# A two-layer graph network on one core: queries spread by fp32 matmuls from an fp32 table, and the closing steps of a layer put in another order

## The chip, the cores and the metric

One Trainium2 chip, one of its cores. The metric is the device time of one execution of the whole program in microseconds. A core has TensorE (PE, with its weight loads shown as PEld), VectorE (DVE), ScalarE (ACT), GpSimd (POOL) and SyncE (SP); each runs its own list of instructions in order and waits on semaphores. DMA transfers are issued from the queues of SP, ACT and POOL.

## The reference

A graph transformer with 12,500 nodes, 200,000 edges sorted by target, 64 features in 4 heads, and two layers:

```python
h = jnp.maximum(_layernorm(x, axis=-1), 0.0)
for l in range(L):                                  # L = 2
    Qh, Kh, Vh = h @ wq, h @ wk, h @ wv             # each (n, 4, 16)
    Eh = edge_attr @ we
    s = sum(Kh[src] * Qh[dst] * Eh, axis=-1) / 4
    score = exp(clip(s, -5, 5))
    wV = segment_sum(Vh[src] * score, dst);  Z = segment_sum(score, dst)
    h1 = layer_norm(h + (wV / (Z + 1e-6)) @ wo + bo, g1, be1)
    h  = layer_norm(h1 + relu(h1 @ w1 + b1) @ w2 + b2, g2, be2)
out = x + h
```

## The kernel before, in words

**Start.** The nodes are 98 windows of 128, taken in 7 chunks of 14. For a chunk DVE normalises (`norm_chunk`: the sum at L973, the centred copy at L974, the sum of squares at L979, thirteen small steps on 14 numbers a lane, and the result `c_h` at L984), ACT squares and copies, PE transposes and projects to keys, values and queries (L655), and ACT stages these in `c_kvq` (L827, `stage_chunk`; the memory is that of `kv`, the buffer of the gathers). SP stores the 128 fp32 numbers of keys and values of a node in `kv_table` (L369). DVE then writes each query number as three bf16 numbers whose sum is the fp32 number: the rounded value, the rounded rest, and the rest of that (`split_step_of`, four instructions, L992 to L998). They are woven into the small steps of the next chunks. SP stores the three parts, 384 bytes a node, in `q_table` (L373). At the end DVE checks the indices (L1040 to L1061) and writes a flag (L1063) that every engine waits for.

**Edges.** The edges are 196 groups of 8 tiles of 128. Four groups are a pass, and the four places of a pass are `s` = 0 to 3; the last group has 3 tiles. POOL gathers the keys and values of one tile's source nodes with one indirect DMA (L501), in a ring of four groups: group n waits for `msg_ready` of group n - 4. Every 16th tile is fetched row by row by SP instead (L404). For a group, PE turns the one-hot matrix that DVE built (L608; target within a window of 80 nodes), ACT copies it to `onehot_t` (L782), and PE multiplies it with the 80 rows `q_win` that SP loaded (L418), three bf16 matmuls a tile, summed in PSUM (L625, `spread_query`). PE projects the edge features (L615). DVE multiplies keys, edges and queries and reduces (L1174, L1183, L1187), clips, ACT takes the exponential, DVE forms the messages (L1205), PE sums them by target (`sum_group`, L632 and L636) on top of the carry of the group before, and ACT copies the sum and writes it to `sums` (`write_sums`, L798 and L804). Its `widen_onehot` (L793) makes the fp32 one-hot for that sum.

**Nodes.** Two passes behind, a pass also serves one item of two node windows: SP loads `nsum` (L429), DVE divides (`divide_sums`, L1094 to L1098), PE transposes and projects (L555, L563), DVE normalises (`first_norm`, L1107 to L1116), PE and ACT run the feed-forward part (L571, L576, L581), DVE normalises again (`second_norm`, from L1126), and in layer 0 PE projects the next keys, values and queries (L590, L600), which ACT stages and stores (`store_kv`, L766 and L770), DVE splits (`split_q`) and ACT stores (`store_q`, L774). The norms are 22 dependent steps each, dealt out over the gaps between the instructions of the groups by tables. The last item of a layer has four windows. It needs the sum of the last group, so its steps lie behind all edges, in passes with `edges=False`. Items are called m (first half, this pass) and b = m - 1 (second half).

What sets the order is the program text of each engine; nothing is scheduled. Layer 1's gathers wait for all of layer 0's stores of keys and values (`wait_kv_table`), SP's loads for those of the queries too (`wait_tables`).

## Time and profile before

| | |
|---|---|
| median of 3 runs | 4072.91 us (4071.44 to 4078.04) |
| the profiled execution | 4071.61 us |
| its span in the profile | 4069.7 us |
| mean granted clock of TensorE | 0.68 |
| PE / PEld busy | 65% / 60% |
| DVE busy | 62% |
| ACT busy | 25% |
| POOL busy | 72% |
| moved | 377.21 MB, mean 93 GB/s |

The span is the time from the first to the last instruction of the profiled execution. Busy shares are means over stages with different limits, and the pause between two instructions of an engine does not count as busy. A granted clock of 1.0 is 2.4 GHz, 0.5 is 1.2 GHz.

### The profile page before, as it was taken

The page shows a single profiled execution, that of the slowest core. Times are in us where ns is not written, and L with a number is a line of the kernel's source. Part 1 is how long each engine was busy: PE and PEld are TensorE (multiplying, and loading weights), DVE is VectorE, ACT ScalarE, POOL GpSimd, SP SyncE. Part 2 cuts the span into 40 slices and gives each one's busy share as a digit, 9 for nine tenths or more (in the row PEclk, how much of TensorE's full clock was granted, in tenths as well). Part 3 has the DMA queues.
Part 4 walks back from the last instruction along what each step waited for, and adds up shares of the span by engine and source line. Part 5 has one row for each costly group of instructions (what it writes and reads, how often), then busy time and mean ns, then how long its engine had stood idle before and what let it go on. Part 6 is the DMA issues. An engine that isn't in the chain of part 4 may idle for free.

```text
span 4069.7 us, 102114 instructions
## 1 busy us (share of the span) xinstructions
PE 2629.1 (65%) x24555; PEld 2453.9 (60%) x24555; DVE 2508.9 (62%) x8926; ACT 1008.6 (25%) x2034; POOL 2931.1 (72%) x3091
## 2 busy tenths in 40 slices
PE   5467667676666667766736666666666666666665
PEld 3466666666566666656636665666656666666564
DVE  7366666666666666666635666666666566666665
ACT  4122222222222222222212222222222222222221
POOL 0777777777777777777737777777777777777773
PEclk8666676667766676677656676766676666666766
DMA  5333333333333333333323333333333333333331
GB/s 173 117 93 95 93 92 96 93 93 92 96 93 92 96 91 93 92 96 93 89 67 106 92 88 91 88 88 90 90 89 89 90 89 88 89 90 89 91 89 49
DMA packets 333264, 377.21 MB, mean 93 GB/s; under 512 B 193890, under 2 KB 231907, under 8 KB 332739
## 3 DMA queue, kind: packets, MB, share of 16 engines
q0 software_dynamic: 98496, 201.92, 18.6%
q1 hardware_dynamic: 163204, 148.86, 12.8%
q10 hardware_dynamic: 71168, 23.01, 2.3%
q14 instruction: 374, 3.06, 0.2%
q8 instruction: 22, 0.36, 0.0%
HBM read 332.19 MB, written 41.28 MB: 92 GB/s over the span
## 4 chain that ended last, share of the span: by engine, by line
POOL 69%; issue 23%; DVE 2%; SPq 2%; PE 1%; DMA 1%; POOLq 1%; ACT 0%; DVEq 0%; ACTq 0%
POOL kv L501 69%; SPq L404 1%; DMA sums<-zeros 0%; POOLq L499 0%; SPq L398 0%; POOLq L497 0%; PE acc_bank L636 0%; DMA kv<-kv_table,src_slot 0%; DMA q_table<-c_split 0%; PE hid_bank L576 0%; DMA q_table<-zeros 0%; PE e_bank L655 0%; DVE rstd L961 0%; DVE msg L1205 0%; DVE ssq L960 0%
## 5 line engine op out<-in xcount | busy, mean ns | idle before, releaser
L501 POOL DMA_INDIRECT kv<-kv_table,src_slot x3078 | 2927.2, 951 | 1086.4 <-issue 994.2
L615 PE MATMUL e_bank<-we_sb,attr 128*128 128x128 f32 x3136 | 755.8, 417 | 1305.6 <-DVE prod L1174 655.5
L615 PEld LDWEIGHTS e_bank<-we_sb,attr 128*128 128x128 f32 x3136 | 650.3, 307 | 1365.0 <-DMA attr<-in_edge_attr_t 759.3
L1174 DVE TENSOR_TENSOR prod<-kv,e_bank 128x512 f32<-128x512 f32 (+1 forms) x392 | 266.2, 679 | 1081.0 <-DMA kv<-kv_table,src_slot 1032.2
L636 PE MATMUL acc_bank<-msg,onehot_f 128*80 128x68 f32 x6272 | 840.2, 321 | 35.0 <-ACT onehot_f L793 35.0
L636 PEld LDWEIGHTS acc_bank<-msg,onehot_f 128*80 128x80 f32 x6272 | 813.2, 236 | 35.6 <-ACT onehot_f L793 35.6
L625 PEld LDWEIGHTS q_bank<-q_win,onehot_t 80*128 80x128 bf16 x9408 | 411.2, 113 | 55.1 <-issue 54.8
L787 ACT ACTIVATE msg<-clip 128x32 f32<-128x32 f32 x392 | 89.8, 229 | 1392.4 <-DVE clip L1193 1355.4
L782 ACT COPY onehot_t<-t_bank 80x1024 bf16<-80x1024 bf16 x393 | 394.0, 1003 | 157.1 <-PE t_bank L608 114.0
L625 PE MATMUL q_bank<-q_win,onehot_t 80*128 80x64 bf16 x9408 | 432.9, 212 | 0.0
L793 ACT CAST onehot_f<-onehot 128x640 f32<-128x640 bf16 x392 | 284.0, 725 | 470.4 <-issue 397.4
L1205 DVE TENSOR_TENSOR msg<-kv,msg 128x192 f32<-128x192 f32 (+2 forms) x1176 | 319.6, 326 | 43.1 <-issue 21.6
L1156 DVE TENSOR_TENSOR onehot<-iota_bank,rel 128x640 bf16<-128x640 f32 x394 | 323.7, 822 | 1.1
L1183 DVE TENSOR_TENSOR prod<-prod,q_bank 128x512 f32<-128x512 f32 x392 | 269.2, 687 | 55.2 <-PE q_bank L625 43.7
L608 PE MATMUL t_bank<-ident_b,onehot 128*80 128x128 bf16 x3144 | 284.0, 242 | 6.5 <-DVE onehot L1156 6.4
L1187 DVE TENSOR_REDUCE logit<-prod 128x32 f32<-128x512 f32 x392 | 268.1, 684 | 7.1
L798 ACT COPY carry<-acc_bank 80x68 f32<-80x68 f32 x392 | 82.8, 211 | 725.1 <-PE acc_bank L636 706.3
L608 PEld LDWEIGHTS t_bank<-ident_b,onehot 128*80 128x80 bf16 x3144 | 230.9, 135 | 6.7 <-DVE onehot L1156 6.7
L632 PEld LDWEIGHTS acc_bank<-carry,carry_onehot 80*80 80x80 f32 x784 | 178.1, 249 | 9.5 <-issue 1.3
L632 PE MATMUL acc_bank<-carry,carry_onehot 80*80 80x68 f32 x784 | 174.3, 325 | 0.0
L1126 DVE TENSOR_TENSOR res<-hid_bank,h_b 128x128 f32<-128x128 f32 x94 | 27.4, 291 | 177.6 <-PE hid_bank L581 175.9
L1161 DVE TENSOR_SCALAR carry_onehot<-iota_bank,carry_rel 80x80 f32<-80x80 f32 x393 | 115.5, 294 | 11.2 <-DVE x_all L1138 11.1
(133 smaller groups left out, 2362.6 us busy)
## 6 DMA issues: line engine op xcount, KB each, us to landing
attr<-in_edge_attr_t SPq DMA_DIRECT2D x392, 256.0 KB
sp_kv<-kv_table SPq DMA_DIRECT2D x6144, 0.5 KB
kv<-kv_table,src_slot POOLq DMA_INDIRECT x3078
q_win<-q_table SPq DMA_DIRECT2D x392, 30.0 KB
sums<-carry ACTq DMA_DIRECT2D x392, 21.2 KB
sums<-zeros SPq DMA_DIRECT2D x8, 850.0 KB, 6.8
nsum<-sums SPq DMA_DIRECT2D x94, 68.0 KB
kv_table<-kvq ACTq DMA_DIRECT2D x47, 128.0 KB
```

The costliest lines, as they stand in the source:

```text
L501: nc.gpsimd.indirect_dma_start(out=kv[:, s, t, :], out_offset=None, in_=kv_table[l][:, :], in_offset=bass.IndirectOffsetOnAxis(ap=src_slot ...
L608: last = pe.transpose(t_bank[:, t, :], onehot[:, s % RING, t, :], ident_b[:])
L615: last = pe.matmul(e_bank[:, t::TILES // 2, :], attr[:, s, t * P:(t + 1) * P], we_sb[:, l, :], start=True, stop=True)
L625: last = pe.matmul(q_bank[:, t, :], onehot_t[:, s % 2, t, :], q_win[:, s % 2, k * D:(k + 1) * D], start=(k == 0), stop=(k == 2))
L632: pe.matmul(acc, carry_onehot[:, s % RING, :], carry[:, (s - 1) % 2, :], start=True, stop=False)
L636: last = pe.matmul(acc, onehot_f[:, s % 2, t, :], msg[:, s % 2, t, :], start=False, stop=(t == TILES - 1))
L782: nc.scalar.copy(onehot_t[:, s % 2], t_bank[:]).then_inc(onehot_t_ready, 1)
L793: nc.scalar.copy(onehot_f[:, s % 2], onehot[:, s % RING]).then_inc(onehot_widened, 1)
L1156: v.tensor_tensor(onehot[:, s % RING], iota_ps.unsqueeze(1).to_broadcast([P, TILES, WIN]), rel[:, bass.ds(g, 1), :].rearrange("p a t -> p ...
L1183: v.tensor_tensor(prod[:], prod[:], q_bank[:], ALU.mult).then_inc(query_used, 1)
L1187: v.tensor_reduce(logit[:], prod[:].rearrange("p t (h d) -> p (t h) d", h=H), X, ALU.add)\
L1205: last = v.tensor_tensor(msg[:, s % 2, t0:t1, 0:D].rearrange("p t (h d) -> p t h d", h=H), kv[:, s, t0:t1, D:2 * D].rearrange("p t (h d) - ...
```

## The change

The query table holds plain fp32, 256 bytes a node. A tile's query is spread by one fp32 matmul, and `onehot_t` and `q_win` are fp32. All splits are gone, in the start, in the passes and in the general path for other indices; SP stores the queries in the start right behind keys and values, and ACT does so in the passes (`store_kvq`). Staging the next data now waits for both stores, and POOL's first gather in layer 0 too, since the queries are stored out of the gathers' memory. At the end of a layer, `sum_group` and `write_sums` of the last group come ahead of the other work of the first pass without edges, `divide_sums` comes ahead of `second_norm`, and in the last pass with edges the steps of the norms at `s` = 3 are held back until the last group's messages are formed.

```diff
-        q_table = [nc.dram_tensor(f"q_table{l}", (Q_ROWS, 3 * D), BF16).ap() for l in range(L)]
+        q_table = [nc.dram_tensor(f"q_table{l}", (Q_ROWS, D), F32).ap() for l in range(L)]
-        q_win = sb("q_win", [WIN, 2, 3 * D], BF16)
+        q_win = sb("q_win", [WIN, 2, D])
-        onehot_t = sb("onehot_t", [WIN, 2, TILES, P], BF16)
+        onehot_t = sb("onehot_t", [WIN, 2, TILES, P])
...
-                for half, (w0, w) in enumerate(HALVES):
-                    sp.wait_ge(c_split_ready, done(2 * c + half))
-                    sp.dma_start(window_rows(q_table[0], c * CH + w0, w), c_split[:, w0:w0 + w])\
+                    sp.dma_start(window_rows(q_table[0], c * CH + w0, w), c_kvq[:, w0:w0 + w, 2 * D:3 * D])\
                         .then_inc(c_q_stored[half], 16)
...
-                    for stored in c_kv_stored:
+                    for stored in (*c_kv_stored, *c_q_stored):
                         pool.wait_ge(stored, 16 * (CHUNKS + 1))
...
-                    for k in range(3):
-                        last = pe.matmul(q_bank[:, t, :], onehot_t[:, s % 2, t, :], q_win[:, s % 2, k * D:(k + 1) * D],
-                                         start=(k == 0), stop=(k == 2))
+                    last = pe.matmul(q_bank[:, t, :], onehot_t[:, s % 2, t, :], q_win[:, s % 2, :], start=True, stop=True)
...
+                        if not edges and first:
+                            sum_group(RING - 1, (l + 1) * GROUPS - 1)
...
-                                if not edges and first:
-                                    sum_group(RING - 1, (l + 1) * GROUPS - 1)
...
-            def store_kv(l, j, m, w):
+            def store_kvq(l, j, m, w):
                 act.wait_ge(kvq_projected, done(m))
-                act.wait_ge(q_split_ready, done(m - 1))
                 act.wait_ge(kv_stored, 16 * (m + 1))
+                act.wait_ge(q_stored, 16 * (m + 1))
...
+                act.dma_start(window_rows(q_table[l + 1], j * PAIR, w), kvq[:, 0:w, 2 * D:3 * D]).then_inc(q_stored, 16)
...
-                    act.wait_ge(c_split_ready, done(2 * (c - 1) + half))
                     act.wait_ge(c_kv_stored[half], 16 * (c + 1))
+                    act.wait_ge(c_q_stored[half], 16 * (c + 1))
...
+                        if not edges and first:
+                            write_sums(l, GROUPS - 1, RING - 1, (l + 1) * GROUPS - 1)
...
                         if not edges:
-                            if third:
-                                split_q(q, wq)
+                            if first:
+                                divide_sums(m, w)
                             if second:
                                 second_norm(l, i - LAG - 1, b, wb, range(NORM_STEPS))
                             if first:
-                                divide_sums(m, w)
                                 first_norm(l, i - LAG, m, w, range(NORM_STEPS))
...
-                            def items(gap):
+                            def items(gap, late=False):
+                                if last_pass and s == RING - 1 and not late:
+                                    return
...
+                            if last_pass and s == RING - 1:
+                                for gap in range(8):
+                                    items(gap, late=True)
```

PE at the end of layer 0, from the spread of the last group on. Line 625 is the spread, 608 the turn of the one-hot, 632 and 636 the sum of a group, 590 and 600 the next layer's projection, 571, 576 and 581 the feed-forward part of item b, 555 the transpose of item m's quotient. Before:

```order
L625 MATMUL q_bank<-q_win,onehot_t 128x64 x24
L608 MATMUL t_bank<-ident_b,onehot 80x128 x8
L590 MATMUL nt_bank<-ident,h 64x128 x2
L632 MATMUL acc_bank<-carry,carry_onehot 80x68
L636 MATMUL acc_bank<-msg,onehot_f 80x68 x8
L600 MATMUL no_bank<-wkvq_sb,h_t 128x192 x2
L571 MATMUL nt_bank<-ident,h 64x128 x2
L576 MATMUL hid_bank<-h_t,w_sb 128x256
L632 MATMUL acc_bank<-carry,carry_onehot 80x68
L636 MATMUL acc_bank<-msg,onehot_f 80x68 x8
L581 MATMUL hid_bank<-w_sb,hid 128x64 x2
L555 MATMUL nt_bank<-ident,attn 64x128 x4
```

And now, with the new line numbers (609 is the spread, 615 and 619 the sum, 556, 561 and 566 the feed-forward part):

```order
L609 MATMUL q_bank<-q_win,onehot_t 128x64 x8
L593 MATMUL t_bank<-ident_b,onehot 80x128 x8
L575 MATMUL nt_bank<-ident,h 64x128 x2
L615 MATMUL acc_bank<-carry,carry_onehot 80x68
L619 MATMUL acc_bank<-msg,onehot_f 80x68 x8
L585 MATMUL no_bank<-wkvq_sb,h_t 128x192 x2
L615 MATMUL acc_bank<-carry,carry_onehot 80x68
L619 MATMUL acc_bank<-msg,onehot_f 80x68 x8
L556 MATMUL nt_bank<-ident,h 64x128 x2
L561 MATMUL hid_bank<-h_t,w_sb 128x256
L566 MATMUL hid_bank<-w_sb,hid 128x64 x2
L540 MATMUL nt_bank<-ident,attn 64x128 x4
```

The last group's sum stands two matmul groups earlier, and the spread is 8 matmuls in place of 24.

DVE at the end of layer 1 (layer 0 has the same order): the last steps of item b's second norm, the division (`zrec`, `attn`) and the first step of item m's first norm. Before:

```order
L1084 TENSOR_TENSOR cen<-cen,rstd 128x128
L1086 TENSOR_TENSOR cen<-cen,norm_sb 128x128
L1088 TENSOR_TENSOR sq<-cen,norm_sb 128x128
L1138 TENSOR_TENSOR x_all<-sq,x_all 128x128
L1094 TENSOR_SCALAR zrec<-nsum 128x16
L1096 RECIPROCAL zrec<-zrec 128x16
L1098 TENSOR_TENSOR attn<-nsum,zrec 128x256
L1107 TENSOR_TENSOR res<-no_bank,h_all 128x256
```

And now, where 1047 is the end of item b's first norm and 1057 the start of its second:

```order
L1019 TENSOR_TENSOR h1<-cen,norm_sb 128x128
L1047 TENSOR_TENSOR h1_b<-h1,b2_sb 128x128
L1025 TENSOR_SCALAR zrec<-nsum 128x16
L1027 RECIPROCAL zrec<-zrec 128x16
L1029 TENSOR_TENSOR attn<-nsum,zrec 128x256
L1057 TENSOR_TENSOR res<-hid_bank,h1_b 128x128
L1005 TENSOR_REDUCE tot<-res 128x2
```

The division stood behind the whole second norm, next to the first norm that needs its result; it now stands ahead of the second norm, which lies between the two.

DVE at the end of the start, from the flag on. Before:

```order
L1063 CAST flag<-nt_bank 1x1
L992 CAST c_split<-kv 128x8x64
L994 TENSOR_TENSOR attr<-kv,c_split 128x512
L996 CAST c_split<-attr 128x8x64
L998 TENSOR_TENSOR c_split<-attr,c_split 128x8x64
L992 CAST c_split<-kv 128x6x64
L994 TENSOR_TENSOR attr<-kv,c_split 128x384
L996 CAST c_split<-attr 128x6x64
L998 TENSOR_TENSOR c_split<-attr,c_split 128x6x64
L1223 TENSOR_LOAD flag
```

And now:

```order
L996 CAST flag<-nt_bank 1x1
L1144 TENSOR_LOAD flag
L1144 ISA x2
L1145 COMPARE_AND_BRANCH
L1147 COPY src_slot<-src_all 128x8 x4
```

The eight splits of the last chunk are gone from between the flag and the first index copy, which the first gather waits for.

## Rows read from the trace of the kernel before

**Rows 1.** The page: the chain that ended last, shares of the span by engine.

```profile
POOL 69%; issue 23%; DVE 2%; SPq 2%; PE 1%; DMA 1%; POOLq 1%; ACT 0%; DVEq 0%; ACTq 0%
```

**Rows 2.** The page's costliest groups: the gathers.

```profile
L501 POOL DMA_INDIRECT kv<-kv_table,src_slot x3078 | 2927.2, 951 | 1086.4 <-issue 994.2
```

**Rows 3.** Timeline of POOL: start, duration, work, count, idle time before it.

```profile
95.71 1.11 POOL L501 DMA_INDIRECT kv<-kv_table,src_slot  x1 [91.29 <-DVE src_slot L1226]
...
156.29 0.94 POOL L501 DMA_INDIRECT kv<-kv_table,src_slot  x1 [0.72 <-issue]
...
2086.09 0.94 POOL L501 DMA_INDIRECT kv<-kv_table,src_slot  x1 [56.47 <-issue]
...
4017.13 0.94 POOL L501 DMA_INDIRECT kv<-kv_table,src_slot  x1 [0.30 <-issue]
```

**Rows 4.** Timeline of the start: first and last chunk on DVE, chunk 0's last staging, first stores.

```profile
5.57 1.08 DVE L973 TENSOR_REDUCE c_tot<-x_all 128x14 f32<-128x896 f32 x1
...
12.62 1.09 DVE L984 SCALAR_TENSOR_TENSOR c_h<-c_cen,c_rstd 128x896 f32<-128x896 f32 x1
...
21.35 0.48 ACT L827 COPY kv<-hid_bank 128x384 f32<-128x384 f32 x1 [0.17 <-PE hid_bank L655]
...
23.93 1.09 SPq L369 DMA_DIRECT2D kv_table<-kv  x2
...
77.37 1.09 DVE L984 SCALAR_TENSOR_TENSOR c_h<-c_cen,c_rstd 128x896 f32<-128x896 f32 x1 [0.22 <-DVE c_rstd L961]
```

**Rows 5.** Timeline of the start's end: index cast, check, flag, index copy.

```profile
75.96 1.50 ACT L840 CAST dst_f<-dst_all 128x1568 f32<-128x1568 int32 x1
...
80.74 1.79 DVE L1043 TENSOR_TENSOR rel<-dst_f,base_f 128x1568 f32<-128x1568 f32 x1
...
89.28 0.15 DVE L1063 CAST flag<-nt_bank 1x1 int32<-1x1 f32 x1 [0.37 <-PE nt_bank L661]
...
94.49 0.39 DVE L1226 COPY src_slot<-src_all 128x8 int32<-128x8 int32 x4 [0.94 <-issue]
```

**Rows 6.** The chain of waits: start and length, the start's last query store to its landing.

```profile
93.72 2.51 DMA q_table<-c_split
```

**Rows 7.** Timeline of PE, one group near layer 0's end, at the low clock.

```profile
2018.21 2.04 PE L615 MATMUL e_bank<-we_sb,attr 128*128 128x128 f32 x8 [1.75 <-DVE prod L1174]
...
2021.46 2.34 PE L636 MATMUL acc_bank<-msg,onehot_f 128*80 128x68 f32 x16
2023.60 1.05 PE L563 MATMUL no_bank<-wo_sb,attn_t 65*128 65x64 f32 x4
2024.44 1.49 PE L625 MATMUL q_bank<-q_win,onehot_t 80*128 80x64 bf16 x24
2025.74 1.05 PE L608 MATMUL t_bank<-ident_b,onehot 128*80 128x128 bf16 x8
```

**Rows 8.** Timeline of PE at the high clock: an edge projection and a spread.

```profile
157.70 1.11 PE L615 MATMUL e_bank<-we_sb,attr 128*128 128x128 f32 x8
...
1015.19 0.87 PE L625 MATMUL q_bank<-q_win,onehot_t 80*128 80x64 bf16 x24
```

**Rows 9.** Timeline of layer 0's end: last spread, sum's copy, item b's norm, item m's.

```profile
2032.48 1.49 PE L625 MATMUL q_bank<-q_win,onehot_t 80*128 80x64 bf16 x24
...
2046.61 0.21 ACT L798 COPY carry<-acc_bank 80x68 f32<-80x68 f32 x1 [2.12 <-PE acc_bank L636]
...
2047.45 0.29 DVE L1126 TENSOR_TENSOR res<-hid_bank,h_b 128x128 f32<-128x128 f32 x1 [4.47 <-PE hid_bank L581]
...
2052.88 0.17 DVE L1094 TENSOR_SCALAR zrec<-nsum 128x16 f32<-128x16 f32 x1
...
2057.71 0.42 DVE L1107 TENSOR_TENSOR res<-no_bank,h_all 128x256 f32<-128x256 f32 x1 [3.92 <-PE no_bank L563]
```

**Rows 10.** Busy time by stretch while nsum loads; last columns: PEclk, DMA share, GB/s.

```profile
2050.50:2051.00 0.50, 0.00 (x0) 0.00 (x0) 0.43 (x3) 0.00 (x0) 0.00 (x0) 0.50 0.26 56
```

**Rows 11.** Timeline of layer 1's end: the start of item m's first norm.

```profile
4046.47 0.42 DVE L1107 TENSOR_TENSOR res<-no_bank,h_all 128x256 f32<-128x256 f32 x1 [3.85 <-PE no_bank L563]
```

More of the change, by code:

```diff
@@ L516, in _ @@
                     wait_kv_table(l)
[L517 to L520 removed]
+                    if l > 0:
                         pool.wait_ge(q_stored, 16 * (l * ITEMS + 1))
@@ L851, in _, with one_pass @@
                 for l in range(L):
-                    def one_pass(i, edges=True, first=True, second=True, third=True, start=False, w=PAIR):
+                    def one_pass(i, edges=True, first=True, second=True, start=False, w=PAIR):
                         m = l * ITEMS + i - LAG
-                        b, q = m - 1, m - 2
+                        b = m - 1
                         wb = PAIR if first else w
-                        wq = PAIR if second else w
+                        if not edges and first:
+                            write_sums(l, GROUPS - 1, RING - 1, (l + 1) * GROUPS - 1)
                         for s in range(RING):
@@ L876, in one_pass @@
                                 relu_hidden(l, b, wb)
-                                if not edges and first:
-                                    write_sums(l, GROUPS - 1, RING - 1, (l + 1) * GROUPS - 1)
                             if second and s == 3:
                                 if l + 1 < L:
-                                    store_kv(l, i - LAG - 1, b, wb)
+                                    store_kvq(l, i - LAG - 1, b, wb)
                                 else:
                                     store_out(i - LAG - 1, b, wb)
-                    one_pass(0, first=False, second=False, third=False, start=True)
-                    one_pass(1, first=False, second=False, third=False)
-                    one_pass(2, second=False, third=False)
-                    one_pass(3, third=False)
-                    with act.Fori(LAG + 2, ITERS) as i:
+                    one_pass(0, first=False, second=False, start=True)
+                    one_pass(1, first=False, second=False)
+                    one_pass(2, second=False)
+                    with act.Fori(LAG + 1, ITERS) as i:
                         one_pass(i)
@@ L1230, in _, with one_pass @@
                 for l in range(L):
-                    def one_pass(t, j, edges=True, first=True, second=True, third=True, start=False, last_pass=False,
-                                 w=PAIR):
+                    def one_pass(t, j, edges=True, first=True, second=True, last_pass=False, w=PAIR):
                         i = 4 * t + j
                         m = l * ITEMS + i - LAG
-                        b, q = m - 1, m - 2
+                        b = m - 1
                         wb = PAIR if first else w
-                        wq = PAIR if second else w
-                        third = third and l + 1 < L
                         if not edges:
-                            if third:
-                                split_q(q, wq)
+                            if first:
+                                divide_sums(m, w)
                             if second:
@@ L1289, in _ @@
                     one_pass(QUADS, 2, edges=False, first=False, w=QUAD)
-                    one_pass(QUADS, 3, edges=False, first=False, second=False, w=QUAD)
             with dve.Else():
```

105 lines of the change are left out of this document (16 added, 89 removed).

## The prediction, as it was put on record before the changed kernel ran

> **What bounds the kernel now.** I read the page's chain of work first: 69% of the span is POOL and 23% is "issue", which here is the pause between two gathers [rows 1]. The reader is to see that one kind of instruction carries the span: 3078 gathers of 951 ns, and idle time before them that is nearly all put down to issue [rows 2]. POOL's timeline then says when that stream runs: it starts at 95.71, stops once, with an idle time of 56.47 that ends at 2086.09, and ends at 4017.13 + 0.94 = 4018.07 [rows 3]. So the span has five parts: 95.7 of start, 1933.9 of gathers, 56.5 between the layers, 1932.0 of gathers, 51.6 of drain. The gather parts are 1539 gathers each, 1.256 apart, and can shrink only if a gather becomes cheaper or a wait in them goes. Inside them I looked for waits: a single one stands out in layer 0, 0.72 in place of 0.30 before the gather at 156.29 [rows 3]. The change can therefore gain or lose in the other 203.8 us, or by making some engine slower than POOL's 10.05 a group (8 gathers).
>
> **The steady part: what is removed and added.** Removed are DVE's four splits per item in layer 0 and a third of the bytes of each query window. DVE waits there for gathers, so this is worth nothing on the path. The price is on PE. The spread is 24 bf16 matmuls in 1.49 at the low clock and in 0.87 at the high one [rows 7, 8]. No row has an fp32 spread. The nearest is the projection of the quotients, whose stationary also has 128 columns and whose moving side also has 64: four records in 1.05, each fp32 matmul being two records [rows 7]. Eight matmuls are 16 records, hence 4 x 1.05 less the overlap of the ends, 3.9 to 4.2, at the low clock. At the high clock the edge projection's 8 records take 1.11 [rows 8], so 2.2 for 16. I take 3.9 and 2.2: 1.3 to 2.4 more per group. The cover is PE's idle time. In a dear group [rows 7] all of it ran at the low clock, and PE went from 2018.21 to 2026.79 = 8.6 us; with 2.4 more it is 11.0, over the period of 10.05. But such a group has an item's work in it as well, and PE then runs without a pause, which in these traces goes with the high clock. The delay of one group, about 1 us, ends in the ring of four groups that POOL keeps ahead, some 30 us. I cost it at nothing; without that cover it would be 392 times up to 1 us. ACT's copy of `onehot_t` writes fp32 in place of bf16 from the same 1024 columns; its other copies do both and I cost it at nothing.
>
> The Trainium skill's page "FP8 and Floating Point Precision" (TensorE Precision Notes) has true fp32 as 4 passes through the array. By that the spread would cost 4/3 of three bf16 passes, an estimated 2.0 us at the low clock, and the dear group would end in time; by the rows above it does not.
>
> **The start.** Seven chunks are 12.62 to 77.37 between first and last `c_h` on DVE, 10.8 a chunk [rows 4]. The first norm has no splits in it: from 5.57 to 12.62, and the next begins when `c_h` has ended, 1.0 later, so 8.1 a chunk. ACT allows that, barely: its last staging copy of chunk 0 ends at 21.83 [rows 4], 8.1 after `c_h` ended at 13.71. Six chunks of 8.1 from 12.62 give 61.2. I add two things. SP's first store comes at 23.93 only, since earlier loads hold it [rows 4]; chunk 1's copies now wait for keys, values and queries of chunk 0, four stores in a row, of which one alone takes 2.51 [rows 6]. I take the first two to have landed at 28, against a wish of 25.5, and half of that to be absorbed: 1.3. And ACT's copies wait longer where PE's clock is low; I take 1.7 in all. The last `c_h` then starts at 64.2, 13.2 earlier.
>
> Behind it: before, POOL began 18.34 later (95.71 - 77.37). Now ACT is free 1.1 after that `c_h` starts and casts the indices for 1.5 [rows 5], so the check can begin at 2.7. From there to the flag it is 8.5 as before (89.28 - 80.74). The eight splits between the flag and the index copy go, so the copy starts 1.1 after the flag and POOL 1.2 after the copy (95.71 - 94.49): 13.5. The stores: ACT's last copy ends 9.2 after `c_h` started, plus 0.5 for the cast, SP issues the last query store at about 10.6, it lands at 13.1 and POOL goes some 1.0 later: 14.1. The later one decides; the tables replace the splits as what POOL waits for. 64.2 + 14.1 = 78.3 in place of 95.71: **17.4 saved**. Bounds: 13 if the chunks keep a period of 8.8, 20 if both additions are nothing.
>
> POOL and SP then start together. Before, the stall at 156.29 hung on SP, which started behind POOL and sets the zero fill of `sums`; with that lag gone I take back its 0.4, and as much between the layers: **0.5 saved**.
>
> **The end of layer 0.** The last spread begins at 2032.48 and the copy of the last sum at 2046.61 [rows 9]. Between them stand the messages of the last group, slowed by norm steps woven in (about 1.1 us), the sum of group 194, the next layer's projection and item b's two matmuls, which now come later. New chain: the spread is up to 2.4 longer and ends at about 2035.5, the turn and item b's transpose end at 2036.5, the sum of group 194 at 2038.2 to 2040 (2.34 at the low clock, [rows 7]), ACT copies, writes and widens in 2.0, and the last sum takes 2.8: its copy starts at 2043.0, 3.6 earlier. nsum is in memory at about 2051.1, the end of the last busy stretch of its load [rows 10], 4.5 after the copy; so now at 2047.5. DVE waits for it ahead of item b's second norm: that is the added wait, and behind it stand the second norm and, through it, PE's transposes of item b. The division is 0.9; the second norm, which took 5.4 (2047.45 to 2052.88), then runs from 2048.5 to 2054.0, while PE projects item m in its shade (that took 2053.8 to 2057.7 before). Item m's first norm starts at 2054.0 in place of 2057.71 [rows 9]: **3.7 saved**, bounds 1.8 (all at the low clock) and 4.8 (second norm not delayed at all). What follows up to the last store is unchanged; the last query store no longer waits for four splits.
>
> **The end of layer 1.** No next projection stands between the sums, so the copy of the last sum comes early enough for the division to end at about 4036.2, when item b's second norm started anyway. It ends at 4041.8 and item m's first norm follows, in place of 4046.47 [rows 11]: **4.6 saved**, bounds 2.5 and 5.
>
> **Sum.** 17.4 + 0.5 + 3.7 + 4.6 = 26.2. The profiled execution took 4071.6, so 4045.4; it is 1.3 below the median of the runs shown, 4072.91, on whose scale I say **4046**.
>
> **The rivals.**
>
> Stores and ACT hold the start. ACT now waits for four stores a chunk in place of two and has no slack at a period of 8.1. If PE's low clock or a landing costs 1.2 per chunk, the period is 9.3, and the start gains 7 less: about 10, the total 19, 4054. For it: 8.1 against 8.1. Against it: ACT's waits for a half reach back a whole chunk. It gets 0.15. The page "DMA: Bandwidth & Descriptors" of the Trainium skill (Specifications) has transfers under 512 bytes pay a read-modify-write; by that rule query rows of 256 bytes are no cheaper to store than those of 384, and this rival gains; no row of before tells the two sizes apart, and the 2.51 is of the larger.
>
> The ends gain nothing: DVE waits for nsum ahead of the second norm, and if the last sum is only 1 us earlier (fp32 spread, sum of group 194 and projection all at the low clock), the second norm starts at 2051.0 and item m's at 2056.5. Then both ends give 2 in place of 8.3: 4053. I give it 0.08.
>
> PE becomes the bound, and the kernel is slower. Point of decision: PE's work per group over 10.05 on average, as in the group shown [rows 7] with the longer spread (11.0). If every group were like it, that is 0.95 x 392 = 370 us, and a third of that if only the passes' dear groups are: 4046 + 125 = 4170 at least. For it: nothing in the rows but that group. Against it: the spread already runs at the high clock in other groups [rows 8], and less idle time should mean more of it. 0.04.
>
> The change doesn't show: POOL's start is held by something else, such as SP's row loads. Then 4065 to 4080. 0.03.
>
> **How the numbers follow.** The forecast has 0.70. Its own range is 4039 to 4051. With the first two rivals, 4053 to 4057, 0.93 is covered; uncertainty of each bound takes that to about 0.85 for 4038 to 4057. 0.2% of this kernel is 8 us, about what a measurement tells from no change; every case but the last two is faster by more: faster 0.93, the same 0.03, slower 0.04.
>
> **What would show it.** Right: the last `c_h` near 64, the first gather near 78 with a query store landing about 1 us ahead; gathers still 1.25 apart with no idle time over 0.4; a gap of about 53 between the layers; item m's first norm in layer 1 23 before the end as before, and 24.7 after the start of the last gather in place of 29.3; 16 fp32 records of a spread in 2.2 to 3.9. Wrong: chunks 9 or more apart, POOL idle before gathers inside a layer, or a second norm that starts well after item b's matmuls have ended.

## The result, and the profile after

The changed kernel took 4048.82 us (median of four runs, 4042.43 to 4051.53) beside 4072.47 of the kernel before (four runs): ratio 0.9937, 95% interval 0.992 to 0.9954. The forecast was 4046, with 4038 to 4057. The profiled execution is the slowest of the four, 4051.53, span 4049.7. Later, on other chips, the same kernel took 4044.3 beside 4071.28 and 4051.64 beside 4078.82: both levels moved by 7, the ratio stayed at 0.9935.

The page of the changed kernel: the chain's shares, and the gathers (count, busy time, mean ns, idle time before). To be read beside [rows 1, 2].

```profile
POOL 69%; issue 23%; SPq 2%; PE 2%; DVE 2%; DMA 1%; POOLq 1%; ACT 0%; ACTq 0%; DVEq 0%
...
L489 POOL DMA_INDIRECT kv<-kv_table,src_slot x3078 | 2931.9, 953 | 1067.2 <-issue 1066.3
```

Its timeline of POOL, beside [rows 3]: first and last gather of each layer.

```profile
78.93 1.11 POOL L489 DMA_INDIRECT kv<-kv_table,src_slot  x1 [74.50 <-issue]
...
2012.45 0.95 POOL L489 DMA_INDIRECT kv<-kv_table,src_slot  x1 [0.30 <-issue]
...
2067.36 0.95 POOL L489 DMA_INDIRECT kv<-kv_table,src_slot  x1 [53.96 <-issue]
...
4002.54 0.95 POOL L489 DMA_INDIRECT kv<-kv_table,src_slot  x1 [0.31 <-issue]
```

From these come the five parts of the span. The last two columns are from two more profiles of the same program (experiments below).

| part, us | before | forecast | after | after, 2nd | after, 3rd |
|---|---|---|---|---|---|
| start | 95.7 | 78.3 | 78.9 | 78.6 | 78.4 |
| gathers, layer 0 | 1933.9 | 1933.5 | 1934.5 | 1932.4 | 1934.2 |
| between the layers | 56.5 | 52.7 | 54.0 | 51.2 | 54.0 |
| gathers, layer 1 | 1932.0 | 1932.0 | 1936.1 | 1932.0 | 1935.7 |
| drain | 51.6 | 47.0 | 46.2 | 47.7 | 48.2 |
| span | 4069.7 | 4043.5 | 4049.7 | 4041.9 | 4050.5 |

The start came as forecast to 0.6 us; no gather has an idle time over 0.35 before it inside a layer. The first profile is 6.2 above the forecast's sum, and 5.1 of that stands in the gathers' two stretches, which are 4.7 longer than before. The pauses between gathers are the same in sum (1086.4 - 91.3 - 56.5 = 938.6 us before, 1067.2 - 74.5 - 54.0 = 938.7 after); each gather lasts a little longer. The view of the gathers' line gives the shortest, middle and longest in ns, before and after:

```profile
L501 POOL DMA_INDIRECT kv<-kv_table,src_slot x3078: 940/944/1144, 95.7 to 4017.1; - x193
...
L489 POOL DMA_INDIRECT kv<-kv_table,src_slot x3078: 943/947/1140, 78.9 to 4002.5; - x193
```

The middle one is 3 ns longer. The timeline rounds the two to 0.94 and 0.95, which looks like 10 ns; with 3078 gathers 10 ns would be 31 us, and the busy time grew by 4.7 (2927.2 to 2931.9).

The end of the start, beside [rows 5, 6]: last chunk, index cast, last query store, flag, index copy (timeline), and the landing of that store (chain of waits).

```profile
64.03 1.09 DVE L953 SCALAR_TENSOR_TENSOR c_h<-c_cen,c_rstd 128x896 f32<-128x896 f32 x1 [0.22 <-DVE c_rstd L932]
...
65.23 1.50 ACT L820 CAST dst_f<-dst_all 128x1568 f32<-128x1568 int32 x1
...
73.48 0.91 SPq L361 DMA_DIRECT2D q_table<-kv  x1
...
75.39 0.15 DVE L996 CAST flag<-nt_bank 1x1 int32<-1x1 f32 x1 [0.37 <-PE nt_bank L644]
...
77.26 0.39 DVE L1147 COPY src_slot<-src_all 128x8 int32<-128x8 int32 x4 [1.72 <-issue]
```

```profile
73.48 4.15 DMA q_table<-kv
```

The store lands at 77.63 and POOL goes 1.3 later, 1.67 after the index copy started, where 1.2 was enough before (95.71 - 94.49 in [rows 3, 5]): the landing held POOL by less than 0.5. It takes 4.15 where the 2.51 of [rows 6] was assumed. The busy times by stretch say why (last three columns: PEclk, DMA share, GB/s): from 72 to 77 the DMA engines are full, with keys, values and queries of the last chunk together.

```profile
70.00:72.00 2.00, 2.00 (x7) 0.95 (x5) 1.97 (x2) 1.50 (x4) 0.00 (x0) 1.00 0.09 26
72.00:73.00 1.00, 0.13 (x1) 0.00 (x0) 1.00 (x1) 0.83 (x3) 0.00 (x0) 1.00 0.97 282
...
75.00:76.00 1.00, 0.19 (x2) 0.11 (x2) 0.17 (x2) 0.00 (x0) 0.00 (x0) 0.62 1.00 285
```

The end of layer 0 on the timeline, beside [rows 9]: last spread, copy of the last sum, division, item b's second norm, item m's first norm.

```profile
2016.29 3.61 PE L609 MATMUL q_bank<-q_win,onehot_t 80*128 80x64 f32 x16
...
2028.11 0.21 ACT L778 COPY carry<-acc_bank 80x68 f32<-80x68 f32 x1 [2.11 <-PE acc_bank L619]
...
2032.65 0.17 DVE L1025 TENSOR_SCALAR zrec<-nsum 128x16 f32<-128x16 f32 x1 [5.22 <-DMA nsum<-sums]
...
2033.49 0.28 DVE L1057 TENSOR_TENSOR res<-hid_bank,h_b 128x128 f32<-128x128 f32 x1
...
2038.91 0.42 DVE L1038 TENSOR_TENSOR res<-no_bank,h_all 128x256 f32<-128x256 f32 x1
```

DVE waits 5.22 for nsum, divides, runs the second norm in 5.4, and item m's first norm follows: the forecast order, with its durations (nsum 4.5 after the copy). Only the copy is 14.7 behind the last gather's end (2013.40) and not 13.4.

### The profile page after: what moved, and what is told of

Same layout as the page of the kernel before. It is cut to its first block, busy times and chain, and to the rows that moved or that the text cites. A ratio compares the mean times of both kernels' runs of the same rounds, so it can differ in the third digit from the quotient of the medians.

```text
span 4049.7 us, 95344 instructions
## 1 busy us (share of the span) xinstructions
PE 3071.8 (76%) x21419; PEld 2910.4 (72%) x21419; DVE 2462.7 (61%) x8678; ACT 1025.3 (25%) x2034; POOL 2935.7 (72%) x3091
## 4 chain that ended last, share of the span: by engine, by line
POOL 69%; issue 23%; SPq 2%; PE 2%; DVE 2%; DMA 1%; POOLq 1%; ACT 0%; ACTq 0%; DVEq 0%
POOL kv L489 69%; SPq L392 1%; DMA sums<-zeros 0%; PE acc_bank L619 0%; PE q_bank L609 0%; POOLq L487 0%; SPq L386 0%; POOLq L485 0%; DMA q_table<-kv 0%; PE e_bank L600 0%; DMA q_table<-zeros 0%; DMA kv<-kv_table,src_slot 0%; PE e_bank L638 0%; DMA nsum<-sums 0%; PE hid_bank L561 0%
## 5 line engine op out<-in xcount | busy, mean ns | idle before, releaser
L489 POOL DMA_INDIRECT kv<-kv_table,src_slot x3078 | 2931.9, 953 | 1067.2 <-issue 1066.3
L600 PE MATMUL e_bank<-we_sb,attr 128*128 128x128 f32 x3136 | 735.0, 409 | 864.5 <-DVE prod L1096 483.9
L600 PEld LDWEIGHTS e_bank<-we_sb,attr 128*128 128x128 f32 x3136 | 635.6, 300 | 917.0 <-issue 485.1
L609 PE MATMUL q_bank<-q_win,onehot_t 80*128 80x64 f32 x6272 | 977.0, 322 | 0.0
L609 PEld LDWEIGHTS q_bank<-q_win,onehot_t 80*128 80x128 f32 x6272 | 936.9, 236 | 52.6 <-issue 52.6
L619 PE MATMUL acc_bank<-msg,onehot_f 128*80 128x68 f32 x6272 | 790.0, 308 | 36.1 <-ACT onehot_f L773 36.0
L619 PEld LDWEIGHTS acc_bank<-msg,onehot_f 128*80 128x80 f32 x6272 | 763.2, 223 | 36.8 <-ACT onehot_f L773 36.8
L762 ACT CAST onehot_t<-t_bank 80x1024 f32<-80x1024 bf16 x393 | 396.2, 1008 | 526.1 <-PE t_bank L593 508.5
L593 PE MATMUL t_bank<-ident_b,onehot 128*80 128x128 bf16 x3144 | 295.2, 248 | 3.1 <-DVE onehot L1078 3.1
L593 PEld LDWEIGHTS t_bank<-ident_b,onehot 128*80 128x80 bf16 x3144 | 252.4, 139 | 3.2 <-DVE onehot L1078 3.2
L615 PEld LDWEIGHTS acc_bank<-carry,carry_onehot 80*80 80x80 f32 x784 | 169.5, 238 | 11.1 <-issue 4.2
L1057 DVE TENSOR_TENSOR res<-hid_bank,h_b 128x128 f32<-128x128 f32 x94 | 27.4, 292 | 143.5 <-PE hid_bank L566 142.3
```

Source lines behind the costliest of these rows:

```text
L489: nc.gpsimd.indirect_dma_start(out=kv[:, s, t, :], out_offset=None, in_=kv_table[l][:, :], in_offset=bass.IndirectOffsetOnAxis(ap=src_slot ...
L593: last = pe.transpose(t_bank[:, t, :], onehot[:, s % RING, t, :], ident_b[:])
L600: last = pe.matmul(e_bank[:, t::TILES // 2, :], attr[:, s, t * P:(t + 1) * P], we_sb[:, l, :], start=True, stop=True)
L609: last = pe.matmul(q_bank[:, t, :], onehot_t[:, s % 2, t, :], q_win[:, s % 2, :], start=True, stop=True)
L615: pe.matmul(acc, carry_onehot[:, s % RING, :], carry[:, (s - 1) % 2, :], start=True, stop=False)
L619: last = pe.matmul(acc, onehot_f[:, s % 2, t, :], msg[:, s % 2, t, :], start=False, stop=(t == TILES - 1))
```

## The experiments

Below, "first norm of m" is the start of item m's first norm, measured from the end of its layer's last gather: 28.1 and 28.4 before, 25.5 and 23.2 after.

**Each half alone.** The first kernel is the changed one with the old order at the layers' ends, on all three engines; the second is the kernel before with only the new order. PE's part of the second (ACT's is alike):

```diff
+                        if not edges and first:
+                            sum_group(RING - 1, (l + 1) * GROUPS - 1)
                         for s in range(RING):
@@
                             if second and s == 0:
                                 project_hidden(l, b, wb)
-                                if not edges and first:
-                                    sum_group(RING - 1, (l + 1) * GROUPS - 1)
```

> The changed kernel with the old order at the end of a layer on all three engines, so only the fp32 queries remain. Theory A (the two halves of the change are independent): the start stays at 78.9, and the ends go back to what they were before, plus the longer spread (up to 2.1 us in layer 0, 0.5 in layer 1): gap between the layers 56.5 to 58.6, first gather to start of the layer 1 drain's first norm 29.3 to 30; total 4072.5 - 16.8 + 0 to 3 = 4056 to 4059. Theory B (the ends gain only through the missing splits of DVE): the ends stay at 54.0 and 46.2 and the total at 4049. On the gathers, theory G1 (fp32 work on PE and ACT makes each gather dearer): the sum of a layer's 1539 gathers is 1465 to 1468 us in both layers. Theory G2 (it differs from one execution to the next whatever the kernel): sums anywhere between 1459 and 1468, with the profiled execution's own time following them.

> The kernel before with only the new order at the end of a layer on PE, ACT and DVE; queries still in three bf16 parts. Theory A: the start stays at 95.7, both ends gain at least what they gained in the changed kernel, and more by the shorter spread: gap 51.8 to 54, drain 45 to 46; total 4072.5 - 8 to 11 = 4062 to 4065. Theory B: the ends gain less than 3 together, total 4069 to 4072. Gathers, G1: sums of 1459 to 1462 in both layers, as before; G2: anywhere between 1459 and 1468.

fp32 queries alone: 4054.8 beside 4071.89 (0.996, 0.9946 to 0.9974), 17.1 less. The order alone: 4061.63 beside the same (0.9974, 0.9963 to 0.9984), 10.3 less. Theory A: 27.4 in sum, against 27.0 for both together in the second measurement. At the two ends the order alone gains 5.3 and 5.1, where the changed kernel gains 2.6 and 5.2 in its first profile. That is PE's clock and not the shorter bf16 spread: both last spreads of this profile ran at the high clock (0.86), and the changed kernel's ends come as early where its spread did (22.8 with a spread of 2.03, 23.2 with one of 1.95, against 22.8 and 23.3 here). First norm of m, layer 0, with fp32 alone (last gather ends at 2012.40):

```profile
2029.59 0.21 ACT L778 COPY carry<-acc_bank 80x68 f32<-80x68 f32 x1 [2.12 <-PE acc_bank L619]
...
2040.70 0.42 DVE L1038 TENSOR_TENSOR res<-no_bank,h_all 128x256 f32<-128x256 f32 x1 [3.92 <-PE no_bank L548]
```

and with the order alone (2030.99):

```profile
2043.07 0.21 ACT L798 COPY carry<-acc_bank 80x68 f32<-80x68 f32 x1 [2.11 <-PE acc_bank L636]
...
2053.77 0.42 DVE L1107 TENSOR_TENSOR res<-no_bank,h_all 128x256 f32<-128x256 f32 x1
```

28.3 and 22.8. The pages give the 3078 gathers 2926.7 us with fp32 alone and 2926.3 with the order alone, no more than the 2927.2 before: G1, that fp32 work makes gathers dearer, falls. The new order has three parts, the early sum, the early division, and the norm steps held back at `s` = 3. The last was never run by itself, so how much of the sum's advance is its doing is not shown.

**Only the division back.**

```diff
                         if not edges:
-                            if first:
-                                divide_sums(m, w)
                             if second:
                                 second_norm(l, i - LAG - 1, b, wb, range(NORM_STEPS))
                             if first:
+                                divide_sums(m, w)
                                 first_norm(l, i - LAG, m, w, range(NORM_STEPS))
```

> The changed kernel with only DVE's part of the end's order undone: item b's second norm again stands ahead of the division, the last sum and its write stay early. Theory D (the place of the division carries the gain, since the second norm can start no sooner than nsum lands): item m's first norm comes 4.3 later in layer 0 and 5 to 6 later in layer 1; total 4049 + 9 to 10 = 4058 to 4059, so the early sum alone is worth almost nothing. Rival (DVE waits for nsum 5.2 and 3.2 us anyway, and the second norm fits into that wait): first norm of item m within 1 us of the changed kernel in both layers, total 4049 to 4051. Gathers: G1 sums of 1465 to 1468; G2 anywhere between 1459 and 1468.

4054.32 (0.9958, 0.9944 to 0.9971), within 0.5 of the kernel with the whole old order. First norm of m comes at 29.4 and 27.7, 3.9 and 4.5 later than in the changed kernel's first profile, where the last sum's copy stands at the same 14.7 and 12.3; 4.3 and 5 to 6 were expected. Layer 0, last gather's end at 2009.72:

```profile
2024.40 0.21 ACT L778 COPY carry<-acc_bank 80x68 f32<-80x68 f32 x1 [2.11 <-PE acc_bank L619]
2028.86 0.29 DVE L1057 TENSOR_TENSOR res<-hid_bank,h_b 128x128 f32<-128x128 f32 x1 [5.15 <-PE hid_bank L566]
2034.28 0.17 DVE L1025 TENSOR_SCALAR zrec<-nsum 128x16 f32<-128x16 f32 x1
2039.11 0.42 DVE L1038 TENSOR_TENSOR res<-no_bank,h_all 128x256 f32<-128x256 f32 x1 [3.92 <-PE no_bank L548]
```

The last sum is as early as in the changed kernel and buys nothing: item b's matmuls now come behind it, so the second norm starts about when nsum lands (19.1 behind the last gather, where the changed kernel's division started at 19.2), and a late division waits for the whole of it. Theory D holds. The division ahead without the early sum wasn't run. Worked out from the copy at 17.2 with fp32 alone, nsum would land at 17.2 + 4.5 = 21.7, and division and second norm would end at 28.0, where they ended before; that neither helps without the other is shown for the sum and argued for the division.

**The same program again.**

> The changed kernel itself, run and profiled again, since its first profile has gathers of 1466 and 1468 us in sum per layer, against 1459 to 1461 in the profiles of four other kernels, two of them with the same fp32 spread. Theory G2 (an execution to execution difference): sums of 1459 to 1462 now, most gathers at 0.94 and not 0.95, gather stretches of 1931 to 1932.5 in place of 1934.5 and 1936.1, and a profiled time of 4042 to 4046. Theory G3 (it belongs to this program, for instance to how it lies in memory): 1465 to 1468 again and 4048 to 4052.

4044.3 beside 4071.28 (0.9935, 0.9922 to 0.9947); the profiled execution took 4043.8. Its gathers (page, then the view of the line) and its gap:

```profile
L489 POOL DMA_INDIRECT kv<-kv_table,src_slot x3078 | 2926.4, 951 | 1063.4 <-issue 1059.7
```

```profile
L489 POOL DMA_INDIRECT kv<-kv_table,src_slot x3078: 940/944/1140, 78.6 to 3993.2; - x193
```

```profile
2062.18 0.94 POOL L489 DMA_INDIRECT kv<-kv_table,src_slot  x1 [51.24 <-issue]
```

G2: back at 944 ns, 2926.4 for all gathers against 2931.9 in the first profile. (The sums per layer in the expectations were added up from the timeline's rounded durations, which makes the step between 1460 and 1467 larger than it is.) By the pages, the thirteen profiles of eleven programs here (all but the one in which PE is the bound) have either 2923.9 to 2927.2 us of gathers (six profiles) or 2930.5 to 2931.9 (seven), and the changed kernel has been at both. What sets the level stays open; it isn't the program. The large groups of DVE and ACT don't move with it: between the changed kernel's first two profiles their means differ by 1 ns at most (DVE's product with the queries is 687 in both).

The gap is 2.7 shorter than in the first profile: first norm of m at 22.8 here, and the last spread took 2.03 and not 3.61, though it began 2.9 behind the last gather in both. So the end of layer 0 goes with PE's clock.

**The start.** The next chunk's sum goes into DVE's wait for ACT's square:

```diff
                 dve.sem_inc(c_step, 1)
+                if ahead:
+                    dve.wait_ge(c_centered, done(c))
+                    sum_chunk(c + 1)
                 dve.wait_ge(c_squared, done(c))
```

> The changed kernel with the sum of the next chunk pulled into DVE's wait for ACT's square in the start (1.08 of work into a wait of 1.01, for six chunks); nothing else changes. Theory P1 (DVE's chain sets the chunks' period of 8.2): the period falls by 1.0, the last c_h comes at 59 in place of 64.0 and the first gather at 74. Theory P2, the rival of the prediction (ACT holds the start: its busy work per chunk is 6.8 and each of seven staging copies waits 0.17 for PE, 8.0 together): the period stays at 8.0 or above, the last c_h at 62.5 to 64, the first gather at 77.5 to 79.

4042.79 (0.9927, 0.9915 to 0.994). The period falls, so DVE's chain set it (P1), but the first gather comes at 77.6 and not at 74:

```profile
29.34 1.09 DVE L962 SCALAR_TENSOR_TENSOR c_h<-c_cen,c_rstd 128x896 f32<-128x896 f32 x1 [0.21 <-DVE c_rstd L933]
40.74 1.09 DVE L962 SCALAR_TENSOR_TENSOR c_h<-c_cen,c_rstd 128x896 f32<-128x896 f32 x1 [0.21 <-DVE c_rstd L933]
48.35 1.09 DVE L962 SCALAR_TENSOR_TENSOR c_h<-c_cen,c_rstd 128x896 f32<-128x896 f32 x1 [0.21 <-DVE c_rstd L933]
```

```profile
28.97 0.48 ACT L808 COPY kv<-e_bank 128x384 f32<-128x384 f32 x1 [3.38 <-DMA q_table<-kv]
```

The chunks are 7.6 apart, but the fourth comes 11.4 after the third: ACT waits 3.38 for the landing of chunk 0's query store. The changed kernel has the same stall (9.8 for that chunk, 8.26 for the later ones). Last `c_h` at 63.3.

To it the copy of `c_h` and the index cast are added on GpSimd:

> As the kernel with the sum ahead, and ACT's copy of c_h into h_all (0.94 a chunk) and its cast of the indices (1.50) go to GpSimd, idle in the start. Both theories: ACT is then relieved by 0.94, and the period is the larger of DVE's 7.2 and ACT's 7.1, if GpSimd's copy stays under 5 (no row has one): last c_h at 58 to 60, the check of the indices 1.2 earlier behind it. What ends the start: if the landing of the last stores decides (DMA engines busy 96% and more from 72 to 77 in the changed kernel), the first gather comes 14 to 15 behind the last c_h as now (14.9), at 73 to 74; if the check of the indices decides, 13.5 behind it, at 72 to 73. Total 5 to 7 less than the changed kernel in the same gathers.

4041.84 (0.9926, 0.9913 to 0.9938), chunks 8.33 apart: more than the 7.6 without. GpSimd's copy is quick, but DVE's centring beside it is not:

```profile
48.88 0.94 POOL L475 COPY h_all<-c_h 128x896 f32 x1 [7.39 <-DVE c_h L965]
48.96 1.80 DVE L953 SCALAR_TENSOR_TENSOR c_cen<-c_tot,x_all 128x896 f32<-128x896 f32 x1 [0.26 <-DVE c_h L965]
```

1.80 in place of 1.09. A cast of the last chunk's time, 0.19 in the changed kernel, grew too:

```profile
64.44 0.95 DVE L989 CAST limit_f<-limit_i 128x47 f32<-128x47 int32 x1
```

The Trainium skill's page "GPSIMD Engine Reference" (Specifications) has the two engines share their interfaces to SBUF, with contention where VectorE's instruction is in a 2-port mode or has two inputs there. The first row, with two inputs, agrees. The cast has one input and grew as well; whether it ran in a 2-port mode no run here shows.

Then the stores' turn: SyncE's two waits behind the chunks.

```diff
-            sp.wait_ge(q_pad_zeroed, 16 * L)
-            sp.wait_ge(indices_loaded, 64)
             with sp.Fori(0, CHUNKS) as c:
                 ...
+            sp.wait_ge(q_pad_zeroed, 16 * L)
+            sp.wait_ge(indices_loaded, 64)
```

> The changed kernel with SyncE's two waits ahead of the chunks' stores (zero rows of the query tables landed, indices landed) moved behind them. The chunks have a period of 8.26 in the second profile of the changed kernel but for one of 9.28 (last c_h at 29.44, then 38.72), in which ACT waits for the landing of chunk 0's query store, issued at 24.48 though its data was ready at 19.8. Theory Q1 (that late first store is the stall): first store at 19.9, all chunks 8.26 apart, last c_h 62.5 in place of 63.5, first gather 77.5 in place of 78.6, and no start with a stall of 2 to 4 us as in two other profiles. Theory Q2 (the landing is held by the loads that fill the DMA queues before it): the store is issued at 19.9 but lands no sooner, and last c_h stays at 63.5.

Q1: seven chunks at 8.26 without a stall, last `c_h` at 62.46, 4040.89 beside 4071.45 (0.9924, 0.9908 to 0.9941). But the first gather comes at 78.33 and not 77.5:

```profile
67.20 1.49 PE L637 MATMUL hid_bank<-wkvq_sb,c_h_t 128*128 128x384 f32 x2
...
72.91 0.91 SPq L358 DMA_DIRECT2D q_table<-kv  x1
...
74.50 0.39 DVE L1146 COPY src_slot<-src_all 128x8 int32<-128x8 int32 x4 [1.72 <-issue]
...
78.33 1.11 POOL L488 DMA_INDIRECT kv<-kv_table,src_slot  x1 [73.91 <-issue]
```

PE's matmuls of the last chunk ran at the low clock (1.49 where 0.81 is the high one's), so the last store left at 72.91, and POOL started 3.8 behind the index copy, where 1.2 was enough before. What ends the start is the landing: in the eleven profiles in which the last chunk's stores are as in the changed kernel, the first gather comes 1.28 to 1.30 behind the landing of the last one, but anything from 1.5 to 3.9 behind the index copy.

**Versions that go further.** The first is early stores, the sum ahead, and ACT's `widen_onehot` ahead of `write_sums`; the second has two more edits, the index cast on GpSimd, and SyncE's stores of the last chunk in three pieces. The last of these and the first's edit on ACT:

```diff
-            with sp.Fori(0, CHUNKS) as c:
+            with sp.Fori(0, CHUNKS - 1) as c:
                 ...
+            store_chunk(CHUNKS - 1, ((0, 0, 4), (0, 4, 4), (1, *HALVES[1])))
@@
+                                widen_onehot(s, n)
                                 if not (start and s == 0):
                                     write_sums(l, 4 * i + s - 1, s - 1, n - 1, start and s == 1)
-                                widen_onehot(s, n)
```

> A version meant to beat the changed kernel: the early stores, the sum of the next chunk pulled into DVE's wait for the square, and on ACT the widening of a group's one-hot ahead of the write of the group before (its 0.72 stood between that write and the last sum at a layer's end; PE waited 1.10 for it). Theory: chunks 7.6 apart from the second on, as between the stalls of the kernel with the sum ahead: last c_h 12.8 + 8.9 + 5 x 7.6 = 59.7, first gather 15 behind it at 74.7, 3.9 sooner than the changed kernel; item m's first norm 0.9 sooner after the last gather in each layer (22 to 24.5 in place of 22.8 to 25.5). Total 5.7 less than the changed kernel in the same gathers, 4038. Rival (the stores set the start once DVE does not): chunks 8.2 apart again, last c_h 62.5, total 4041 to 4042.

> The changed kernel a third time, as the neighbour of the last version on the same chip. From its second profile: first gather 78.6 (up to 4 later if PE falls to its low clock near 28 us), gather stretches of 1932 (or 1934 to 1936 if this profile has the dear gathers of 0.95), item m's first norm 22.8 to 25.5 after the last gather, by PE's clock; median 4042 to 4047.

> The version with all three edits, and two more for the start: the cast of the indices (1.50 on ACT, ahead of the last chunk's copies) goes to GpSimd, early and once (2.35 there; DVE may lose 0.7 beside it), and the last chunk's first eight windows are stored in two pieces, so that their bytes leave 1.3 sooner. Theory (the landing of the last stores decides, DMA engines full from the first of them on): last c_h at 60.7, the last query store issued 0.9 sooner after it, first gather at 72.8 to 74 in place of 75.0. Rival (the check of the indices decides: flag 11 and index copy 13 behind the last c_h): the check also starts sooner, and the first gather comes no earlier than 73.5. Total 4035 to 4037 in the same gathers as the changed kernel's 4044, ratio to the changed kernel 0.998.

The first took 4037.92 beside 4071.45 (0.9916, 0.9899 to 0.9933): chunks 7.6 apart, first gather at 75.0. The changed kernel was not run beside it, and the intervals of the two ratios overlap. In the last session the changed kernel took 4051.64 (4049.1 to 4057.2; 4042 to 4047 was expected), this last version 4043.37 (4042.5 to 4046.7) and before 4078.82, with the dear gathers in both profiles: 0.9916 (0.9903 to 0.993) to before and 0.998 to the changed kernel, 8.3 less. Between the two profiles the start is 4.1 shorter, the gap 2.9, the drain 2.2, the gathers 0.6. The edit on ACT has only a part of the ends: beside the changed kernel's third profile, all four last spreads at the low clock, the first version has first norm of m at 25.2 and 23.9 in place of 25.5 and 25.2 (0.9 each was expected); in the last version the gap's last spread ran nearly at the high clock (2.15). Its chain of waits in the start runs through the kernel's test of the indices now, and its first gather waits for the index copy and no longer for the landing (chain of waits; timeline):

```profile
67.88 1.80 DVE chk L1005
...
71.50 0.16 DVE flag L1014
```

```profile
73.05 0.39 DVE L1165 COPY src_slot<-src_all 128x8 int32<-128x8 int32 x4 [1.41 <-issue]
...
74.32 1.13 POOL L498 DMA_INDIRECT kv<-kv_table,src_slot  x1 [54.98 <-DVE src_slot L1165]
```

**Where PE becomes the bound.** Each spread matmul issued twice, then four times:

```diff
-                    last = pe.matmul(q_bank[:, t, :], ...)
+                    for again in range(2):
+                        last = pe.matmul(q_bank[:, t, :], ...)
```

> The changed kernel with each of the eight spread matmuls issued twice into the same place, so that PE has another 16 fp32 records per group (the result is the same). It tests the point of decision of the third rival: 10.05 us of PE work per group. Theory K1 (more work brings the high clock, so PE stays short of 10.05): a group is 7.8 on average now and becomes 7.8 + 1.95 or less, granted clock up from 0.69 to 0.85 or more, gathers 1.256 apart as before, total within 5 of the changed kernel. Theory K2 (the clock stays at its mix): 7.8 + 2.5 = 10.3 on average, dear groups 14.6, PE becomes the bound: gathers wait for messages and the total grows by 0.25 x 392 = 100 us or more.

> The changed kernel with each spread matmul issued four times into the same place, to find the point from which PE is the bound (the prediction's third rival, 10.05 us of PE work a group). Twice gave 9.2 us busy a group and no wait of POOL. Four times, all at the high clock: 7.8 x 1.95 / 2.5 = 6.1 for a group with one spread, and three more of 1.95: 11.9; at the clock mix of the kernel with two: 6.9 + 3 x 2.2 = 13.5. Theory (PE's work over 10.05 decides): groups 11.9 to 13.5 apart, total 4044 + 392 x (1.9 to 3.4) = 4770 to 5390, POOL waiting for messages. Rival (other waits of PE in a group add to its work): more than 5390.

Twice: 4050.41 beside 4071.28 (0.9955, 0.9943 to 0.9966), 6 above the changed kernel of the same session; the gathers are not touched. Its profiled execution, the fastest of its six runs, is 1.7 longer than the changed kernel's, with a longer stall in the start (first gather at 82.4, 3.8 later); where the rest of the 6 lies no profile shows. Four times, one run: 6076.1, groups 15.04 apart in layer 0 and 14.58 in layer 1. The page's busy times, twice and four times:

```profile
PE 3620.8 (90%) x27691; PEld 3490.6 (86%) x27691; DVE 2452.9 (61%) x8678; ACT 1020.8 (25%) x2034; POOL 2927.7 (72%) x3091
```

```profile
PE 5979.9 (98%) x40235; PEld 5885.6 (97%) x40235; DVE 2454.1 (40%) x8678; ACT 1014.2 (17%) x2034; POOL 2911.3 (48%) x3091
```

9.2 us of PE per group (3620.8 over 392) hide under POOL's 10.05, and 15.3 don't: the point of decision lies between, as it should, though nothing nearer to it was run. The size missed the range: 15.3 a group against 11.9 to 13.5. The granted clock did not rise but fell from 0.75 to 0.68, and a spread cost 2.5 where it had cost 2.2 with two (3926.0 and 1724.1 us of L610 on the pages, over 4 x 392 and 2 x 392). PE without a pause, with four (PEclk is third from the end):

```profile
1000.00:2000.00 1000.00, 1000.00 (x6698) 985.76 (x6697) 395.27 (x1421) 167.32 (x342) 483.88 (x513) 0.68 0.21 59
```

## Why the prediction held, and where it didn't

- **The start, 17.4.** Measured 16.8, 17.1 and 17.3. Chunks came 8.26 apart where I took 8.1, and the one stall was 1.5 where I added 1.3; the last `c_h` at 64.0 against 64.2. Behind it "stores decide" was right, narrowly: flag and index copy came 11.4 and 13.2 after that `c_h`, the step from flag to index copy taking 1.9 where I took 1.1, so that path alone would have given 14.5, and the landing gave 14.9. The landing takes 4.15 and not 2.51, but SyncE issued the last store 9.4 after `c_h` and not 10.6, so the two misses cancel in part, and 14.9 against 14.1 is partly luck. The step that failed is the landing's price: I took it from a store beside which no keys and values went out (mean DMA share 0.66 while it was under way, against 0.87 now).
- **The stalls, 0.5.** The one at 156.29 is gone, 0.4, and a smaller one of 0.15 in layer 1 (at 2146.24 before). The prediction's words, "as much between the layers", would make 0.8; its figure is 0.5.
- **The end of layer 0, 3.7.** The term was mis-sized in the first profile: first norm of m 2.6 sooner, 5.3 in the second and 2.6 in the third. All of it is when the last sum's copy comes, 14.7, 11.9 and 14.7 behind the last gather where I took 13.4; behind the copy every duration was as forecast. PE's clock makes the difference (last spread 3.61, 2.03 and 3.62): the forecast's 13.4 lies between what its two levels give.
- **The end of layer 1, 4.6.** First norm of m 5.2, 4.0 and 3.2 sooner. The six ends of the three profiles average 24.4 for first norm of m, 3.8 less than before; the sum of both ends is 7.6 against 8.3.
- **The steady part, nothing.** True of the change: with cheap gathers on both sides the stretches are 1932.4 and 1932.0 against 1933.9 and 1932.0. It failed as a term of the sum in two profiles: costed at nothing, it came to 4.7 and 4.0 more than before, because the gather's cost has two levels that I didn't know of. No other miss is as large.
- **The spread, 3.9 and 2.2.** 3.61 and 1.95. The estimate from the four passes of the Trainium skill's page "FP8 and Floating Point Precision" (TensorE Precision Notes), 2.0 at the low clock, was too low by 1.6. 16 records of fp32 with 128 columns in the stationary cost 2.4 times 24 of bf16 (1.49).
- **The rivals.** "Stores and ACT hold the start" did not come: the landings cost one stall, not 1.2 a chunk. "PE becomes the bound" did not come, but one of my reasons against it falls: that less idle time should mean more of the high clock, as PE without a pause was said to go with it (0.68 with four spreads and PE busy all the time). "The ends gain nothing" did not come: 7.6 at both ends on average and not 2, though layer 0 at the low clock gained only 2.6.
- **The sum.** 26.2 forecast; 27.0 and 27.2 between medians of the same session, 23.7 in the first. There the four runs of each kernel are spread over 6.6 and 9.1 us (4071.44 to 4078.04, 4042.43 to 4051.53); that the gathers' two levels do that is likely, but only one run of each was profiled. On the scale of the median, 4072.91 - 26.2 is 4046.7, so 4047 would have followed and not 4046.

## What to carry to other kernels

When a profiled time misses a forecast by a few us spread thinly over thousands of equal instructions, look at that instruction's commonest duration, in ns, before looking for a cause in the edit, and profile the same program once more. Moving a producer earlier gains only if its consumer's place in the queue moves as well: the early sum was worth nothing behind the second norm. Price a transfer by how full the DMA engines will be when it is issued, not by a lone one of its kind.

## What the runs showed of the hardware

- The indirect gather has two levels, a middle duration of 944 to 945 ns or of 947. The level was the same in both layers of each profile, and between the changed kernel's profiles it is worth 4.9 to 5.5 us over the 3078 gathers (2926.4, 2931.3 and 2931.9). In one session all nine runs of the kernel before took 4078.4 to 4079.9, against 4069 to 4074 for most others; none of the nine was profiled, so that this is the same thing is not shown.
- PE without a pause did not keep its high clock. The granted clock was 0.68 with PE busy 65% of the span, 0.69 at 76%, 0.75 at 90% and 0.68 at 98%. (The last chunk's projections in the start, also without a pause, had 1.00: the stretch 70 to 72 above.) The Trainium skill's page "TensorE: Matmul & The Clock Gate" (Part 1) has the gate open with activity; the first three figures would agree, the last does not.
- A copy on GpSimd stretched DVE's two-input instruction beside it by 0.71 us and a one-input cast by 0.76.
